# A twelve-stage transformer kernel: score products of 32 rows in pairs in the first two cross attentions, and weight products at another place

### What does this kernel compute?

```python
x = x + _L0_xattn_ref(_layernorm(x, axis=-1), ctx_768, Wq, bq, Wk, bk, Wv, bv, Wo, bo)   # 1, guarded
x = x + _L0_attn_ref(...)      # 2 linear attention
x = x + _L0_ffn_ref(...)       # 3 mixture of eight experts
x = x + _L1_xattn_ref(_layernorm(x, axis=-1), ctx_768, Wq, bq, Wkv, bkv, Wo, bo)         # 4
...                            # 5 to 12: two more attentions, an LSTM, a scan, three mixtures
# a cross attention: softmax((xn @ Wq + bq) (ctx @ Wk + bk)^T / sqrt(8)) (ctx @ Wv + bv) @ Wo + bo
# the first one limits scores to +-1e4, and where they hold a NaN it takes the mean of the values instead
```

### What does the change do?

The query operand of the two attentions becomes one tile qd: for every batch 32 queries times four heads, masked by own4, which repeats every four heads, so that the 32 rows of a group hold only that group's heads. A score product contracts over the 32 rows of its group, and two such products (banks 0, 1 or 2, 3) make one pair with one signal. VectorE limits and takes the maximum of a pair, 1024 columns, in one instruction; in the first attention ScalarE's Tanh, which looks for NaNs, also takes 1024 columns and writes over the scores. The turned tiles go through banks 4 and 5; VectorE copies the even ones and number 13, ScalarE the other odd ones, in both attentions. Scores of a pair are issued one step ahead, after the turns of the pair before. Four turns of the identity stand before the scores of each pair from the third in the first attention, ten at the start of the second, and eight at the end of both. The copy of the turned inverse moves from VectorE to ScalarE, and in the first attention the inverse itself to GpSimd. The weight products move to the end of the first feed forward in place of nine turns of the identity, with copies on ScalarE before the norm's transpose instead of behind it; nine turns instead of three follow them. In the diff removed lines that the listing above shows are left out.

```diff
-        clipped = k3T[:, 0:1024].rearrange("p (a k) -> p a k", a=2)
-        guard_out = k3T[:, 1024:1536]
+        clipped = k3T[:, :].rearrange("p (a k) -> p a k", a=2)
...
-        WEIGHT_ROUNDS = {3: ((0, (4, 5)), (1, (6, 3))), 5: ((2, (5, 6)),), 6: ((3, (2, 3)),)}
+        WEIGHT_ROUNDS = {3: ((0, (0, 1)), (1, (2, 3))), 5: ((2, (5, 6)),), 6: ((3, (2, 3)),)}
...
+        PAIRS = NG // 2
+        TURNED_BY_ACT = (1, 3, 5, 7, 9, 11, 15)
...
+        PV_BANK = (6, 6, 6, 0)
+        L0_KEYS = {-1: ((0, 4),), 0: ((1, 5), (2, 6)), 1: ((3, 7),)}
+        L0_VALUES = {1: ((0, 6),), 2: ((1, 6), (2, 7)), 3: ((3, 7),)}
+        scored_pair = [psum[:, 1024 * k:1024 * k + 1024] for k in range(2)]
...
-            pool.wait_ge(load["late"], 16)
-            n.done(pool.tensor_scalar(u_half[:, :], w("lstm_u"), 0.5, None, ALU.mult))
+            pool.wait_ge(load["early_rest"], 16)
+            for b in range(B):
+                pool.wait_ge(rden_ready, b + 1)
+                if b:
+                    pool.wait_ge(inverse_in_psum, b)
+                pool.tensor_tensor(inverse[:, :, :], w("head32").unsqueeze(1).to_broadcast([128, HG, 32]),
+                                   rden[:, b * HG:(b + 1) * HG].unsqueeze(2).to_broadcast([128, HG, 32]), ALU.mult).then_inc(inverse_ready, 1)
+                if b == 1:
+                    pool.wait_ge(load["late"], 16)
+                    n.done(pool.tensor_scalar(u_half[:, :], w("lstm_u"), 0.5, None, ALU.mult))
...
+                for p in range(PAIRS + 3):
+                    if p >= 4 and p % 2 == 0:
+                        b = (p - 4) // 2
+                        act.wait_ge(inverse_in_psum, B * layer + b + 1)
+                        if b:
+                            act.wait_ge(own_ready, B * layer + b)
+                        act.copy(turned_inverse[:, :], banks[7][:, 384:512]).then_inc(inverse_out, 1)
+                    if p < PAIRS:
                         if layer == 0:
...
+                            act.wait_ge(clip_ready, p + 1)
+                            act.activation(scored_pair[p % 2], scored_pair[p % 2], ACT.Tanh, accum_out=nan_sum[:, p:p + 1]).then_inc(guard_read, 1)
+                        act.wait_ge(negmax_ready, PAIRS * layer + p + 1)
+                        for k in range(2):
+                            i = 2 * p + k
+                            if i >= 2:
+                                act.wait_ge(probsT_in_psum, g0 + i - 1)
+                            src = clipped[:, p % 2, k * SK:(k + 1) * SK] if layer == 0 else banks[2 * (p % 2) + k][:, :]
+                            act.activation(probs[:, k, :], src, ACT.Exp, bias=negmax[:, i:i + 1],
+                                           accum_out=den[:, i:i + 1]).then_inc(probs_ready, 1)
+                    if layer == 0:
+                        for b, bank in L0_KEYS.get(p, ()):
+                            context_keys(0, b, bank)
+                    if 1 <= p <= PAIRS and 2 * p - 1 in TURNED_BY_ACT:
+                        j = 2 * p - 1
                         act.wait_ge(probsT_in_psum, g0 + j + 1)
...
+                        if j % 4 == 1 and j >= 2 * HG:
                             act.wait_ge(pc_in_psum, B * layer + j // HG - 1)
...
+                        act.copy(probs_turned(layer, j), banks[5][:, :]).then_inc(turned_act, 1)
...
-            context3_squares(8, 12)
+            context3_squares(8, 10)
+            pair_weights(3)
+            context3_squares(10, 12)
             turn_norm(3)
-            pair_weights(3)
...
+                def scores(p):
+                    b = p // 2
+                    if p % 2 == 0:
+                        pe.wait_ge(qbd_ready, layer + 1)
                         pe.wait_ge(keys_ready, B * layer + b + 1)
...
+                    if p >= 2:
                         if layer == 0:
...
+                            pe.wait_ge(guard_read, p - 1)
+                            fill(4, 2 * (p % 2))
                         else:
...
+                            pe.wait_ge(probs_ready, g0 + 2 * p - 2)
+                    for k in range(2):
+                        hg = 2 * (p % 2) + k
+                        rows_ = slice(32 * hg, 32 * hg + 32)
+                        ins = pe.matmul(banks[hg][:, :], qd[rows_, b * 128:(b + 1) * 128], big_b[rows_, b * SK:(b + 1) * SK],
+                                        start=True, stop=True)
+                    ins.then_inc(scores_in_psum, 1)
+                def copied(i):
+                    pe.wait_ge(turned_act if i in TURNED_BY_ACT else turned_dve, turned_count(layer, i))
                 def turn_probs(i):
                     pe.wait_ge(probs_ready, g0 + i + 1)
                     if i >= 2:
...
+                        copied(i - 2)
+                    elif layer == 0:
+                        pe.wait_ge(keys_ready, i + 1)
                     for c in range(CK):
...
+                        ins = pe.transpose(banks[4 + i % 2][:, c * 128:(c + 1) * 128], probs[:, i % 2, c * 128:(c + 1) * 128], ident)
                     ins.then_inc(probsT_in_psum, 1)
                 def weighted(b, c):
                     if c == 0:
...
+                        copied(4 * b + 2)
+                        copied(4 * b + 3)
+                        pe.wait_ge(v_ready, B * layer + max(b + 1, 2 if layer == 0 else 0))
+                        if 1 <= b < 3:
+                            pe.wait_ge(own_ready, B * layer + b)
                     for hg in range(HG):
                         k = b * CK + c
...
+                        ins = pe.matmul(banks[PV_BANK[b]][32 * hg:32 * hg + 32, 0:128], big_c[:, k * D + 32 * hg:k * D + 32 * hg + 32],
                                         probs_turned(layer, b * HG + hg)[:, c * 128:(c + 1) * 128],
                                         start=c == 0, stop=c == CK - 1, skip_group_check=True)
                     if c == CK - 1:
...
                     if b:
                         pe.wait_ge(inverse_out, B * layer + b)
                     elif layer == 0:
...
+                        pe.wait_ge(v_ready, 4)
+                    pe.transpose(banks[7][:, 384:512], inverse[:, :, :].rearrange("p g n -> p (g n)"), ident).then_inc(inverse_in_psum, 1)
+                for p in range(PAIRS + 3):
+                    if p == 0:
+                        scores(0)
+                    if 1 <= p <= PAIRS:
+                        turn_probs(2 * p - 2)
+                        turn_probs(2 * p - 1)
+                    if 1 <= p < PAIRS - 1:
+                        scores(p + 1)
+                    if layer == 0 and p in L0_KEYS:
+                        for b, bank in L0_KEYS[p]:
+                            if b == 1:
+                                pe.wait_ge(load["ctxT_rest"], 16)
+                            context_keys(0, b, bank)
+                    if p == 0:
+                        scores(1)
+                        if layer == 1:
+                            fill(10)
+                    if layer == 0 and p in L0_VALUES:
+                        for b, bank in L0_VALUES[p]:
+                            if b == 0:
+                                pe.wait_ge(load["early_rest"], 16)
+                            pe.wait_ge(keys_ready, 4 if bank == 7 else 3)
+                            if b == 1:
+                                pe.wait_ge(v_ready, 1)
+                            if b == 3:
+                                pe.wait_ge(v_ready, 3)
+                            context_values(0, b, bank)
+                    if 3 <= p < PAIRS + 3:
+                        b, half = (p - 3) // 2, (p - 3) % 2
+                        if p < PAIRS + 1:
+                            weighted(b, 2 * half)
+                            weighted(b, 2 * half + 1)
...
+                        if half == 0:
+                            turn_inverse(b)
+                        if p >= PAIRS + 1:
+                            weighted(b, 2 * half)
+                            weighted(b, 2 * half + 1)
+                fill(8, 1)
...
-                    fill(9, 0)
+                    pair_weights(3)
...
-            keep_warm(3, 3); pair_weights(3); turn_norm(3); context_attention(1)
+            keep_warm(3); turn_norm(3); context_attention(1)
...
-                for b in range(B):
-                    v.tensor_tensor(big_a[:, b * 512:b * 512 + 512].rearrange("p (h q) -> p h q", h=H),
-                                    qT[:, b * S:(b + 1) * S].unsqueeze(1).to_broadcast([128, H, S]),
-                                    w("head16").unsqueeze(2).to_broadcast([128, H, S]), ALU.mult).then_inc(qbd_ready, 1)
+                v.tensor_tensor(qd.rearrange("p (b h q) -> p b h q", b=B, h=4),
+                                qT[:, :].rearrange("p (b q) -> p b q", b=B).unsqueeze(2).to_broadcast([128, B, 4, S]),
+                                w("own4").unsqueeze(1).unsqueeze(3).to_broadcast([128, B, 4, S]), ALU.mult).then_inc(qbd_ready, 1)
...
+                def turned(j):
```

(125 more changed lines are left out.)

79 lines of the change are left out of this document (8 added, 71 removed).

### What did one profiled run look like?

How to read it: one execution, slowest core, us unless ns; L and a number is a source line. 1 busy time by engine, 2 the same in 40 slices (tenths; PEclk the granted TensorE clock), 3 DMA queues, 4 the chain that set the end, 5 groups by cost and what they waited for, 6 DMA issues and landing times.

```text
span 292.0 us, 5616 instructions
## 1 busy us (share of the span) xinstructions
PE 265.0 (91%) x2156; PEld 204.7 (70%) x2156; DVE 185.2 (63%) x507; ACT 121.9 (42%) x319; POOL 45.8 (16%) x48
## 2 busy tenths in 40 slices
PE   8799997787969997989779999999799889988996
PEld 7375555656925555779757777798699568877996
DVE  1779795665569788485857868632476552453874
ACT  1498993346465441555215555513222131511220
POOL 3002000000029000000050075003000048200000
PEclk9999999999999999999999999999999997999999
DMA  6699997000000000000064000019000500000000
GB/s 173 233 413 434 402 423 290 0 2 0 2 1 1 0 2 2 0 2 0 3 224 207 2 0 3 1 34 395 4 2 0 233 21 0 2 1 2 0 2 9
DMA packets 4045, 25.76 MB, mean 88 GB/s; under 512 B 498, under 2 KB 1138, under 8 KB 2356
## 3 DMA queue, kind: packets, MB, share of 16 engines
q1 hardware_dynamic: 4020, 25.41, 22.1%
HBM read 25.35 MB, written 0.07 MB: 87 GB/s over the span
## 4 chain that ended last, share of the span: by engine, by line
PE 74%; DVE 15%; ACT 5%; issue 5%; POOL 1%; POOLq 0%; DVEq 0%; ACTq 0%
PE psum L969 10%; PE psum L751 9%; PE psum L982 6%; PE psum L874 5%; PE psum L897 4%; PE psum L761 4%; PE psum L773 3%; PE psum L725 2%; PE psum L888 2%; PE psum L1197 2%; PE psum L709 2%; PE psum L1250 2%; PE psum L731 2%; PE psum L1116 2%; PE psum L863 1%
## 5 line engine op out<-in xcount | busy, mean ns | idle before, releaser
L751 PE MATMUL psum<-big_b,big_a 128*128 128x512 f32 x64 | 34.5, 623 | 4.0 <-DVE big_a L1307 2.4
L407 POOL TENSOR_TENSOR nw<-nw,minus_half 128x1 f32<-128x1 f32 x13 | 7.2, 551 | 168.6 <-DVE nw L1287 137.6
L761 PEld LDWEIGHTS psum<-early,probs 128*128 128x128 f32 x128 | 15.7, 141 | 16.7 <-issue 14.6
L575 ACT ACTIVATE probsT<-psum 128x256 f32<-128x256 f32 (+2 forms) x24 | 11.7, 490 | 29.8 <-PE psum L969 29.8
L1553 DVE SCALAR_TENSOR_TENSOR act_a<-probsT,psum 128x256 f32<-128x256 f32 (+2 forms) x24 | 13.3, 552 | 14.2 <-ACT probsT L575 14.0
L969 PE MATMUL psum<-xnT,f_w 128*128 128x128 f32 x160 | 20.4, 277 | 0.5 <-DVE big_a L1562 0.5
L761 PE MATMUL psum<-early,probs 128*128 128x128 f32 x128 | 19.3, 273 | 1.4 <-ACT kv L514 1.1
L982 PE MATMUL psum<-f_w,big_a 128*128 128x128 f32 x128 | 17.9, 278 | 2.1 <-DVE x L1570 1.9
L969 PEld LDWEIGHTS psum<-xnT,f_w 128*128 128x128 f32 x160 | 18.9, 192 | 0.8 <-DVE big_a L1562 0.6
L543 ACT ACTIVATE probs<-psum,negmax 128x512 f32<-128x512 f32 x16 | 11.0, 687 | 17.7 <-DVE negmax L1419 16.2
L1419 DVE TENSOR_REDUCE negmax<-psum 128x1 f32<-128x512 f32 x16 | 11.0, 688 | 11.0 <-PE psum L874 10.9
(11 more groups left out here) (372 smaller groups left out, 591.5 us busy)
## 6 DMA issues: line engine op xcount, KB each, us to landing
f_w<-in_f_w SPq DMA_DIRECT2D x3, 1024.0 KB, 16.8
late<-in_late SPq DMA_DIRECT2D x1, 2954.5 KB, 12.8
f_w<-in_f_w SPq DMA_DIRECT2D x1, 2048.0 KB, 22.0
f_w<-in_f_wg SPq DMA_DIRECT2D x1, 2048.0 KB, 7.9
f_w<-in_f_wd SPq DMA_DIRECT2D x2, 1024.0 KB, 9.4
f_wg<-in_f_wg SPq DMA_DIRECT2D x1, 1536.0 KB, 28.2
f_wu<-in_f_wu SPq DMA_DIRECT2D x1, 1536.0 KB, 27.4
f_wd<-in_f_wd SPq DMA_DIRECT2D x1, 1536.0 KB, 29.2
```

The source lines that it names most:

```text
L575: act.activation(tg[:, e % 2, 0:C], banks[e % 2][:, 0:C], ACT.Tanh, scale=0.5).then_inc(tanh_ready, 1)
L751: pe.matmul(banks[i % 2][:, :], big_a[:, i * 128:(i + 1) * 128], big_b[:, b * SK:(b + 1) * SK], start=True, stop=True).then_inc(scores_in_ ...
L761: ins = pe.transpose(banks[2 + i % 2][:, c * 128:(c + 1) * 128], probs[:, i % 2, c * 128:(c + 1) * 128], ident)
```

### How fast was the old version?

| what | value |
|---|---|
| time, median of 3 runs (lowest, highest) | 293.16 us (292.38, 297.61) |
| time of the profiled execution, and its span in the trace | 293.9 us, 292.0 us |
| TensorE matmul busy (PE) | 265.0 us, 91% of the span |
| VectorE (DVE), ScalarE (ACT), GpSimd (POOL) busy | 185.2, 121.9, 45.8 us |
| granted TensorE clock, mean of the span | 0.994 |
| chain that ended last: TensorE, VectorE, ScalarE | 74%, 15%, 5% |
| first cross attention, from the query operand to the sum into x | 9.05 to 50.3 us |
| second cross attention, from the query product to the last product | 80.7 to 115.6 us |
| first attention: Tanh of 512, its accumulator read, the copy of a turned tile | 0.60, 0.20, 0.58 us |

### What was expected?

It took TensorE to bound both attentions' steady part, other engines after the change. Gains of 5.5 us in the second attention, 1.5 in the first and 0 from weight products made 7, from 293.2 to 286.0 us, range 281.0 to 291.5.

### What happened to the run time?

Change in run time: -1.3%.

| | before | changed |
|---|---|---|
| first comparison, median (lowest to highest) | 294.11 us (292.38 to 297.61) | 290.96 us (288.35 to 294.05) |
| second comparison, on another occasion | 294.01 us (292.31 to 297.41) | 289.02 us (287.16 to 294.64) |
| ratio, first and second | | 0.9872 [0.9832, 0.9912], 0.9817 [0.9719, 0.9915] |
| executions with a granted clock of 1.00 throughout | 292.3 us (six of them, 292.25 to 292.53) | 287.16 us (one) |

The ratios leave out executions more than 1.5% above the fastest of the same kernel, so they differ a little from the ratios of the medians. By them the change makes the kernel faster by 1.3% and 1.8% in the two comparisons; 2.4% were forecast. The executions of the changed kernel differ by their mean granted clock: 287.16 us at 1.000, 288.43 at 0.994, 288.35 to 289.73 at 0.988, 292.18 at 0.976.

The account below looks back on a forecast made before the run.

Parts of the forecast that it names:

- the case without overlap: Both attentions: if the 32-row products do not overlap, a pair takes 3.5 us and the kernel about 291 us.
- column strips: Score products: column strips overlap in the earlier trace; rows expected to do the same, a pair's scores at about 0.9 us.
- Second attention: Second attention: VectorE needs 2.8 us per pair, ScalarE 2.3, TensorE 2.6; about 5.5 us less in all.
- five pairs at 0.9: Second attention: five full pairs give back 0.9 us each.
- the single query product 1.5: Second attention: one query product instead of four, with the bias sum, gives back 1.5 us.
- the first maximum and the tail: Second attention: the wider first maximum and a longer tail take 1 us.
- Weight products: Before the second attention: they leave the norm's path, but more warm-up turns and earlier copies give that back; 0 us.
- Width of VectorE's operations: Both attentions: a 1024-wide VectorE operation should take about 1.23 us, from 0.69 at 512.
- The first step that failed: First attention: only the early pairs, which carry key and value products, gain, about 1.5 us.
- The second step that failed: Granted clock in both attentions: its fall to the lower level was named only as the strongest way to slower, about 305 us.
- The sum of 7 us: Whole kernel: the gains of both attentions, with weight products at 0, take it from 293.2 to 286 us.
- the way to a much slower kernel: Both attentions: lower clock makes 2.6 us per pair 5.2, about 305 us; chance of slower 0.11.

### Why was the prediction right about one attention and wrong about the size?

The main cause of the measured gain is that two 32-row score products in different row groups run at the same time. A pair's scores take 1.06 us with different rows, 1.72 with the products put back to all 128 rows, and 1.91 with both over the same 32 rows. With 128 rows and the rest of the change kept, the kernel took 294.0 us at a clock of 1.00, against 287.2 with 32 rows; the spans in the traces are 292.3 and 285.4. So the overlap is worth 6.9 us, 3.1 in the first attention and 3.7 in the second with its norm. The rest of the change costs 1.7 us, since before takes 292.3 at that clock; what is left is 5.1. The prediction gave about 291 us for the case without overlap, so it had the rest of the change as a gain. For the pair it gave about 0.9 us, from column strips that overlap in the trace before. The Trainium skill ("TensorEngine Tiling (Array Packing)", Key Properties) says that different tiles can load weights and multiply in parallel; the trace agrees, with 1.06 us for a pair in different row groups against 1.91 in the same one.

Where the prediction stood on this, it was right:

- **Second attention: forecast 5.5 us, measured 5.2.** From the end of the feed forward to the end of its last product the stage went from 38.78 to 33.55 us. From the first query operand to the last maximum it is 22.53 us instead of 28.21, and TensorE is no longer busy throughout (20.22 of 22.53). What follows the last maximum grew from 5.08 to 5.43 us. That the sum came so near is partly luck. The forecast's own terms (five pairs at 0.9, the single query product 1.5, less 1 for the first maximum and the tail) add up to 5.0 and not 5.5. The five last pairs take 3.11 us each, from end to end of their maxima, instead of 3.73: they give 3.1 us and not 4.5, and the start of the stage gives 2.5. VectorE, which was to need 2.8 us per pair, is busy for only 16.53 of 22.53; the chain of waits passes through TensorE, VectorE and ScalarE in turn.
- **Weight products: forecast 0, measured 0.1 the wrong way.** From the end of the feed forward to the end of the first query operand the time is 5.59 us instead of 5.49. In the chain after, ScalarE's copies of them and its squares, 77.5 to 80.1 us, stand ahead of the copy of xnT, as forecast.
- **Width of VectorE's operations**: forecast 1.23 us for 1024 columns, measured 1.22.

The first step that failed is the first attention, where 1.5 us were forecast for its early pairs, those that carry key and value products. At a clock of 1.00 the stage went from 40.99 to 40.75 us. The overlap gives 3.1 us there, and the rest of the change, which the forecast charged with nothing, takes 2.9: with the products put back to 128 rows the stage took 43.87 us. Of these 2.9 us the six groups of four identity turns before the scores stand in that chain of waits with 2.6; in the changed kernel's chain four groups stand, with 1.75, and whether that would be saved without them is not shown. The early pairs do not gain, they lose. The first pair passes limits (1.24), maximum (1.23) and Exp (1.52) one after another before the first turn. VectorE later waits 2.7 us for the first value product, whose copy stands ahead of the third pair's limits in its own order. The rows of VectorE, first that copy and those limits after, then the same limits (the fifth tile's) before:

```profile
19.58 0.69 DVE L1408 COPY big_c<-psum 128x512 f32<-128x512 f32 x1 [2.70 <-PE psum L757]
20.19 1.21 DVE L1397 TENSOR_SCALAR k3T<-psum 128x1024 f32<-128x1024 f32 x1
...
18.75 0.69 DVE L1330 TENSOR_SCALAR k3T<-psum 128x512 f32<-128x512 f32 x1
```

From the query operand to these limits the stage takes 11.28 us (8.91 to 20.19), where it took 9.70 before (9.05 to 18.75). The six later pairs give 1.75 us back, where the forecast gave them nothing: from the third pair's limits to the fifth's and on to the last maximum they take 8.49 and 14.93 us, against 9.05 and 16.12 before.

The forecast held that VectorE binds these later pairs at 3.8 us each. It is busy for 3.67 us per pair, but a pair takes 4.15, and TensorE, with the identity turns and the other products of the stage, is busy for 3.86, where 2.6 were forecast. With the scores issued ahead of the turns a pair took 3.96 us, with VectorE busy for 14.63 of 15.44 us and TensorE for 14.77. So part of a pair is waiting, and which of the two engines binds is not separated. The Trainium skill points to the readers of PSUM in "TensorEngine Tiling (Array Packing)", PSUM Bottleneck: tiling speeds up TensorE but not the emptying of PSUM. This trace agrees in direction: from the fifth pair's limits to the last maximum TensorE is busy for 12.96 of 14.93 us (15.69 of 16.12 before) and VectorE for 13.47 (13.80 of 16.12). But half of VectorE's wide operations, the maxima of 1.23 us, read the limited scores and not PSUM.

The second step that failed is the clock. The sum of 7 us was worked out at the higher level, with no term for the clock, and a lower clock was only named as the way to a much slower kernel, about 305 us, in both attentions. (Ten pairs at the 1.5 us it gives would make 308.) It came in part: eight executions of the changed kernel had mean clocks of 1.000, 0.994, 0.988 three times, 0.976 and 0.971 twice. In the profiled execution at 0.971 it came in the first attention alone: that stage had a mean clock of 0.82 and took 47.97 us instead of 40.75, while the second with its norm took 33.55 as at 1.000. At 1.000 the kernel takes 287.2 us (one execution), and before takes 292.3 (six): 5.1 us. The medians are 290.96 and 289.02 us, 3.8 and 1.9 above the full clock; those of before are 294.11 and 294.01, 1.8 and 1.7 above it. The clock so takes back 2.0 us of the gain in one comparison and 0.2 in the other, which leaves 3.2 and 5.0.

That the rows of the score products can move the clock is shown by two runs that differ in nothing else. With both products of a pair over the same 32 rows, all four executions had mean clocks of 0.950 to 0.961, and the kernel took 309.74 us; with 128 rows, in the same order, ten executions had 0.983 to 1.000. In the profile with 32 rows the clock was 0.50 from 12.4 to 29.0 us, with TensorE busy for all of it; with 128 rows it was 1.00 there. This 0.50 is 1.2 GHz instead of 2.4; the Trainium skill ("TensorE: Matmul & The Clock Gate", Part 1) names these two states, and the traces agree. Not shown is what part of a fall in the changed kernel itself is due to the rows and what part to its longer waits. With the four identity turns before the scores taken out in the first attention the kernel took 291.86 us at clocks of 0.959 to 0.988, and with 37 more such turns in the waits 288.65 at 0.988 to 1.000. Neither differs from the changed kernel beyond the noise, so whether such turns keep the clock up stays open.

### What carries over to other kernels?

Products with a short contraction belong into different row groups; every pair here also wrote to different banks, and that was not varied. The overlap alone was 6.9 us here, more than the whole gain of 5.1 at the full clock. Before counting it, add up what the rest of the change costs in each stage, at the same clock: in the first attention pairs of tiles made the first pass through the pipeline longer (11.28 us instead of 9.70), and the rest of the change took 2.9 of the 3.1 us that the overlap gave. Add up the other engines too: VectorE, at 3.67 us per pair there, leaves little to gain. And a sum worked out at the full clock needs a term for the granted clock when a change leaves TensorE with fewer rows in use or more waits, not only a remote chance of a fall.

### What did the runs show of the hardware that was not expected?

The granted clock stayed at its lower level, 0.50, for 16.6 us in which TensorE was busy without a gap, with score products over the same 32 rows, which do not overlap. It had fallen at 12.4 us, after a stretch from 7 to 10 us with 1.35 us of work and one from there on without a gap; with 128 rows TensorE was busy for as long in both stretches and the clock stayed at 1.00. Two 32-row products in the same row group are even slower than two of 128 rows, 1.91 us against 1.72, at the same clock. Between executions of one kernel the clock differs: the changed one ran at a mean of 0.971 to 1.000, and took 294.6 to 287.2 us.
